# First logits of a graph attention layer: where the turned one-hots are made, and how many groups of rows are buffered

## The diff under test

The one-hots are no longer made edge by edge and then turned. ScalarE copies the column of node numbers to bf16 (`lob`), two groups ahead. TensorE multiplies that column, broadcast over 128 columns as the weights, by the identity, so that every partition of a PSUM tile holds the line of 128 numbers (`psL`, two tiles of two banks each; before, one such tile for the turning). VectorE compares `psL` with each partition's number and writes the turned one-hots in bf16 itself; ScalarE's copy of 1024 elements a partition is gone. VectorE makes the comparison for the next group ahead of the present group's logits. `E.lane` holds the partition's number modulo 64. The rows have eight buffers in place of four, and the loop takes eight groups an iteration.

```diff
--- before.py
+++ after.py
@@ -945,53 +945,56 @@
         def pst(name, shape):
             return banks(nc, st, name, shape)
 
-        rows = tmp("l0_rows", [P, U, GS, RS], F32)
-        oh = tmp("l0_oh", [P, 2, GS, 2, B], BF16)
+        UR = 8
+        rows = tmp("l0_rows", [P, UR, GS, RS], F32)
+        lob = tmp("l0_lob", [P, UR, GS], BF16)
         ohT = tmp("l0_ohT", [P, 2, GS, P], BF16)
         prod = tmp("l0_prod", [P, 2, GS, B], F32)
         dot = tmp("l0_dot", [P, 2, GS, H], F32)
-        psT = pst("l0_psT", [P, GS, P])
+        psL = [pst(f"l0_psL{k}", [P, GS, P]) for k in (0, 1)]
         psQ = [pst(f"l0_psQ{k}", [P, GS, P]) for k in (0, 1)]
-        s_in = [sem(f"l0_in{u}") for u in range(U)]
-        s_used, s_keys, s_oh, s_T, s_ohT, s_q, s_link = (
-            sem("l0_" + k) for k in ("used", "keys", "oh", "T", "ohT", "q", "link"))
-        n, rest = divmod(NT // GS, U)
+        s_in = [sem(f"l0_in{u}") for u in range(UR)]
+        s_used, s_keys, s_lo, s_L, s_ohT, s_q, s_link = (
+            sem("l0_" + k) for k in ("used", "keys", "lo", "L", "ohT", "q", "link"))
+        n, rest = divmod(NT // GS, UR)
+        assert rest >= 2
         ss = E.ss.rearrange("p (t f) -> p t f", f=RS)
 
         def at(it, u):
-            return bass.ds(it * (U * GS) + u * GS, GS)
+            return bass.ds(it * (UR * GS) + u * GS, GS)
 
         with nc.Block() as block:
             @block.sync
             def _(sp):
                 def load(it, u):
-                    sp.wait_ge(s_used, it * U + u + 1)
-                    sp.wait_ge(s_keys, it * U + u + 1)
+                    sp.wait_ge(s_used, it * UR + u + 1)
+                    sp.wait_ge(s_keys, it * UR + u + 1)
                     sp.dma_start(rows[:, u], ss[:, at(it, u), :]).then_inc(s_in[u], 16)
 
                 with sp.Fori(0, n) as it:
-                    for u in range(U):
+                    for u in range(UR):
                         load(it, u)
                 for u in range(rest):
                     load(n, u)
-                for u in range(U):
+                for u in range(UR):
                     sp.wait_ge(s_in[u], 16 * (n + (u < rest)))
 
             @block.tensor
             def _(pe):
-                def turned(par):
+                def lines(u):
                     for j in range(GS):
-                        last = twice(nc, psT[:, j], oh[:, par, j], E)
-                    last.then_inc(s_T, 1)
+                        last = nc.tensor.matmul(psL[u % 2][:, j], bc(lob[:, u, j:j + 1], [P, P]), E.identb[:, :],
+                                                start=True, stop=True)
+                    last.then_inc(s_L, 1)
 
                 def queries(it, u, blocks, final):
-                    par, g1 = u % 2, it * U + u + 1
+                    par, g1 = u % 2, it * UR + u + 1
                     if not final:
-                        pe.wait_ge(s_oh, g1 + 1)
+                        pe.wait_ge(s_lo, g1 + 1)
                         pe.wait_ge(s_ohT, g1)
-                        turned(1 - par)
-                    pe.wait_ge(s_ohT, g1)
-                    pe.wait_ge(s_used, g1 + U - 2)
+                        lines((u + 1) % UR)
+                    pe.wait_ge(s_ohT, g1 + 1)
+                    pe.wait_ge(s_used, g1 + UR - 2)
                     for j in range(GS):
                         nc.tensor.matmul(psQ[par][:, j, 0:B + H], ohT[:, par, j], E.qA[:, bass.ds(blocks[j], 1), :],
                                          start=(j % 4 == 0), stop=False)
@@ -1001,47 +1004,47 @@
                     last.then_inc(s_q, 1)
 
                 pe.sem_inc(s_q, 2)
-                pe.wait_ge(s_oh, 1)
-                turned(0)
+                pe.wait_ge(s_lo, 1)
+                lines(0)
                 with pe.Fori(0, n) as it:
-                    for u in range(U):
-                        queries(it, u, eight_blocks(nc, PE, E.blkS, it * U + u, E.NB), False)
+                    for u in range(UR):
+                        queries(it, u, eight_blocks(nc, PE, E.blkS, it * UR + u, E.NB), False)
                 for u in range(rest):
-                    queries(n, u, eight_blocks(nc, PE, E.blkS, n * U + u, E.NB), u == rest - 1)
+                    queries(n, u, eight_blocks(nc, PE, E.blkS, n * UR + u, E.NB), u == rest - 1)
 
             @block.scalar
             def _(act):
-                def copies(it, u):
-                    par, g1 = u % 2, it * U + u + 1
-                    act.wait_ge(s_T, g1)
-                    act.wait_ge(s_q, g1)
-                    nc.scalar.activation(ohT[:, par], psT[:, :, :], ACT.Copy).then_inc(s_ohT, 1)
+                def low(it, u):
                     act.wait_ge(s_in[u], 16 * it + 16)
+                    nc.scalar.activation(lob[:, u], rows[:, u, :, 2 * B + 1], ACT.Copy).then_inc(s_lo, 1)
+
+                def copies(it, u, ahead):
+                    if ahead:
+                        low(it + (u + 2) // UR, (u + 2) % UR)
                     nc.scalar.activation(E.keyS[:, at(it, u)], rows[:, u, :, 2 * B], ACT.Copy)
                     nc.scalar.activation(E.loS[:, at(it, u)], rows[:, u, :, 2 * B + 1], ACT.Copy).then_inc(s_keys, 1)
 
-                act.sem_inc(s_keys, U)
+                act.sem_inc(s_keys, UR)
+                for u in (0, 1):
+                    low(0, u)
                 with act.Fori(0, n) as it:
-                    for u in range(U):
-                        copies(it, u)
+                    for u in range(UR):
+                        copies(it, u, True)
                 for u in range(rest):
-                    copies(n, u)
+                    copies(n, u, u + 2 < rest)
 
             @block.vector
             def _(dve):
                 link = Link(dve, s_link)
 
-                def onehots(it, u):
-                    dve.wait_ge(s_in[u], 16 * it + 16)
-                    nc.vector.tensor_tensor(oh[:, u % 2], bc(E.iotab[:, None, None, :], [P, GS, 2, B]),
-                                            bc(rows[:, u, :, 2 * B + 1][:, :, None, None], [P, GS, 2, B]),
-                                            ALU.is_equal).then_inc(s_oh, 1)
-
-                def logits(it, u, ahead):
-                    par, g1 = u % 2, it * U + u + 1
+                def onehots(it, u, g1):
+                    dve.wait_ge(s_L, g1)
+                    nc.vector.tensor_scalar(ohT[:, u % 2], psL[u % 2], E.lane[:, 0:1], None, ALU.is_equal).then_inc(s_ohT, 1)
+
+                def logits(it, u, ahead=True):
+                    par, g1 = u % 2, it * UR + u + 1
                     if ahead:
-                        dve.wait_ge(s_T, g1)
-                        onehots(it + (u + 2) // U, (u + 2) % U)
+                        onehots(it, u + 1, g1 + 1)
                     dve.wait_ge(s_q, g1 + 2)
                     link(nc.vector.tensor_tensor(prod[:, par], rows[:, u, :, 0:B], psQ[par][:, :, 0:B], ALU.mult))
                     link(nc.vector.tensor_reduce(dot[:, par], prod[:, par].rearrange("p t (h j) -> p t h j", h=H),
@@ -1049,17 +1052,17 @@
                     nc.vector.tensor_tensor(E.lg0[:, at(it, u), :], dot[:, par], psQ[par][:, :, B:B + H],
                                             ALU.add).then_inc(s_used, 1)
 
-                dve.sem_inc(s_used, U)
-                for u in (0, 1):
-                    onehots(0, u)
+                dve.sem_inc(s_used, UR)
+                dve.sem_inc(s_ohT, 1)
+                onehots(0, 0, 1)
                 with dve.Fori(0, n) as it:
-                    link.loop(0, it, 2 * U)
-                    for u in range(U):
-                        logits(it, u, True)
-                    assert link.n == 2 * U, link.n
-                link.loop(0, n, 2 * U)
+                    link.loop(0, it, 2 * UR)
+                    for u in range(UR):
+                        logits(it, u)
+                    assert link.n == 2 * UR, link.n
+                link.loop(0, n, 2 * UR)
                 for u in range(rest):
-                    logits(n, u, False)
+                    logits(n, u, u + 1 < rest)
 
 
 def phase_softmax(nc, E, sem, n, lg, key, H, sums):
```

## The computation

```python
h_keys = jnp.einsum('nhd,hkd->nhk', x, Wk)
h_queries = jnp.einsum('nhd,hkd->nhk', x, Wq)
W_k = ssp(edge_attr @ wk1_w + wk1_b) @ wk2_w + wk2_b
keys_j = W_k[:, None, :] * h_keys[col] @ wkl_w + wkl_b
queries_i = h_queries[row]                                  # row: source node of the edge
qk = jnp.sum(queries_i * keys_j, -1) / jnp.sqrt(DK)         # the stage's logits
...                                                         # softmax over row, weighted sum, dense layers, second layer
```

## Baseline

| what | us |
|---|---|
| kernel, median of three runs (lowest to highest) | 3037.8 (3036.13 to 3038.94) |
| profiled execution: its own time | 3031.06 |
| profiled execution: span of the core | 3029.3 |
| first one-hots of the stage start | 1422.15 |
| last addition of logits starts | 1615.20 |

### Profiler output for the unedited kernel

One profiled execution on the slowest core, in us unless ns is written; L12 is line 12 of the kernel. 1 busy time (PEld: TensorE's weight loads), 2 busy tenths in 40 slices (PEclk: granted clock), 3 DMA queues, 4 the chain that ended last, 5 costly groups with the idle time before them and its releaser, 6 DMA issues. The chain is left out here.

```text
span 3029.3 us, 47141 instructions
## 1 busy us (share of the span) xinstructions
PE 1972.5 (65%) x12965; PEld 1360.3 (45%) x12966; DVE 1669.8 (55%) x3692; ACT 552.9 (18%) x1243; POOL 1310.7 (43%) x1330
## 2 busy tenths in 40 slices
PE   7757666665277777773774566440817456988998
PEld 3344344343144444442664555330716445865444
DVE  5667666666366666664886664334534666663000
ACT  4603323322011111111331002000000000012221
POOL 2107777777177777774000000577777760000000
PEclk9975555555577666665555885555555555569999
DMA  9961111111333333332551660562424351210000
GB/s 146 269 172 42 40 38 40 39 38 31 139 101 98 102 100 101 99 101 73 159 161 43 212 210 1 137 170 64 114 67 105 88 94 53 66 31 1 0 0 11
DMA packets 143000, 269.20 MB, mean 89 GB/s; under 512 B 50539, under 2 KB 57459, under 8 KB 142692
## 3 DMA queue, kind: packets, MB, share of 16 engines
q1 hardware_dynamic: 82276, 156.17, 18.5%
q0 software_dynamic: 50944, 90.02, 12.9%
q10 hardware_dynamic: 9728, 22.39, 2.0%
HBM read 176.44 MB, written 93.60 MB: 89 GB/s over the span
## 5 line engine op out<-in xcount | busy, mean ns | idle before, releaser
L1633 POOL DMA_INDIRECT y_g<-table,srcI x440 | 433.8, 986 | 236.9 <-issue 133.6
L920 POOL DMA_INDIRECT by_src<-payS,RS_row x440 | 435.4, 990 | 204.2 <-issue 137.1
L2656 POOL DMA_INDIRECT by_dst<-payD,RD_row x416 | 403.2, 969 | 192.1 <-issue 129.2
L1760 PE MATMUL y_ps<-rows,y_val 128*128 x1248 | 285.7, 420 | 61.8 <-DVE y_val L1893 60.9
L1760 PEld LDWEIGHTS y_ps<-rows,y_val 128*128 128x128 f32 x1248 | 272.0, 330 | 96.8 <-issue 96.8
L846 PE MATMUL psKV<-scratch,ohDT 128*128 x1320 | 180.9, 281 | 79.0 <-DVE payS L894 79.0
L1893 DVE SCALAR_TENSOR_TENSOR y_val<-y_nodes,keyD,y_lg 128x128 f32 x624 | 171.0, 347 | 108.6 <-issue 108.6
L846 PEld LDWEIGHTS psKV<-scratch,ohDT 128*128 128x128 bf16 x1320 | 135.8, 104 | 140.8 <-issue 105.5
L2081 PE MATMUL d_ps<-d_feat,w1T 128*128 x448 | 184.4, 558 | 5.9 <-ACT d_feat L2126 5.9
L1381 POOL MEMSET scratch<- 1x3200 f32 x1 | 2.8, 2757 | 400.2 <-POOLq L1228 400.2
L208 PE MATMUL RS_psP<-RS_ohlo,RS_ohhi 128*128 128x512 f16 x448 | 97.1, 387 | 82.2 <-DVE RS_ohlo L195 82.2
(11 more groups left out here) (569 smaller groups left out, 4095.9 us busy)
## 6 DMA issues: line engine op xcount, KB each, us to landing
by_src<-unset POOLq DMA_DIRECT2D x8, 3770.0 KB
l_rows<-by_src SPq DMA_DIRECT2D x58, 520.0 KB
a_rows<-by_src SPq DMA_DIRECT2D x58, 520.0 KB, 4.5
rows<-by_dst_h SPq DMA_DIRECT2D x78, 292.0 KB
by_dst_h<-y_g ACTq DMA_DIRECT2D x55, 292.0 KB, 2.2
RS_line<-line_src SPq DMA_DIRECT2D x57, 256.0 KB, 3.3
lineD<-line_dst SPq DMA_DIRECT2D x57, 256.0 KB, 3.4
y_line<-line_dst SPq DMA_DIRECT2D x57, 256.0 KB
```

The costliest lines, as they stand in the source:

```text
L920: nc.gpsimd.indirect_dma_start(out=E.ss_rows, out_offset=bass.IndirectOffsetOnAxis(ap=R.row[:, par, j:j + 1], axis=0), in_=pay[:, par, j, ...
L1633: nc.gpsimd.indirect_dma_start(out=g[:, par, j, :], out_offset=None, in_=E.table1, in_offset=bass.IndirectOffsetOnAxis(ap=E.srcI[:, i * GS ...
L1760: nc.tensor.matmul(psA[u][:, bass.ds(at[WIN + j], 1), 0:V], val[:, u, j], rows[:, u, bass.ds(at[j], 1), 0:V], start=False, stop=False)
L2656: nc.gpsimd.indirect_dma_start(out=E.sd_rows, out_offset=bass.IndirectOffsetOnAxis(ap=R.row[:, par, j:j + 1], axis=0), in_=pay[:, par, j, ...
```

## Measured

The kernel needs nearly the same time, 0.26% less.

The kernel takes 3030.69 us (3027.23 to 3033.14, 12 runs) against 3038.4 us before in the same runs: a ratio of 0.9974, with a 95% interval of 0.9967 to 0.9981. That is 7.9 us, and by the interval 5.8 to 10.0 us. In the profiled executions the stage, counted from the issue of its first load to the end of its last addition, went from 199.8 us (1418.66 to 1618.44) to 194.3 us (1422.23 to 1616.52). One profile of each kernel says 5.5 us; the rest of the span moves by several us either way between executions (2829.5 us in the profile before, 2836.2 after). The stage's last addition before the change starts at 1618.25 us; the one at 1615.20 is that of the group before the last.

A forecast was written before the change was run, and what follows sets the result against it. Loads set the pace before, near 3.29 us a group; with eight buffers TensorE would bound it at about 3.12 us. Over 57 groups that is 10 us less, start and end unchanged: 3028 us, range 3014 to 3036.

The forecast's parts named there:

- the forecast of 10 us: Stage of 58 groups: from 3.29 to about 3.12 us a group over 57 groups, 10 us less.
- Eight buffers take that wait away: Row loads: about 0.4 us of waiting in each group goes, as a load then has six groups of time.
- TensorE becomes the bound, at 3.1 us a group: Stage's groups: 2.44 us from spreading to queries' end plus idle issue make about 3.1 us, if granted clock stays 0.50.
- 0.65 to 0.73 us of idle issue: TensorE, ahead of each group: the cost of the register loads of block numbers, 0.65 to 0.73 us.
- The start and end of the stage, taken as unchanged: Stage outside its 57 counted groups: start and end assumed to take the same time as before.
- VectorE's comparison costs 1.27 us from PSUM: VectorE's comparison of 1024 elements a partition: estimated 1.27 us from PSUM against 1.23 us before.
- ScalarE's copy leaves a loop that is not the bound: ScalarE's 1024-element copy: its removal is from a loop that does not set the pace; no gain counted.
- The way to a slower kernel: TensorE's queries and VectorE's work alternate instead of overlapping: some 3.5 us a group, kernel 3050 us; chance of slower 0.08.

## Afterwards

### Why the prediction was right, and where its account was not

**The outcome.** It said 10 us faster, 3028 us, within 3014 to 3036. The kernel became faster by a ratio of 0.9974 (0.9967 to 0.9981), that is 7.9 us, to 3030.69 us. The stage of first logits, which alone was changed, accounts for 5.5 us of it in the two profiles (199.8 to 194.3 us, and 194.4 in another profile of the changed kernel). The difference between 5.5 and 7.9 us is open; a second timing gave 7.3 us, with an interval from 4.6, and in the five kernels made to test the account the time gained was at most 0.4 us above the stage's gain (each of these timings is uncertain by some 3 us). That the forecast of 10 us comes so near to 7.9 us is in part luck: in the stage, the only part that it counted, a little over half of it came.

**The main cause.** Before, VectorE began a group's one-hots from the rows themselves, some 3.7 us after the addition that freed their buffer, and idled about 0.4 us a group for the load. Now it compares lines of numbers that TensorE spreads over all partitions, and its own first use of the rows is the product, much later. With the new one-hots alone, at the old four buffers and four groups an iteration, the wait was gone, the stage took 194.5 us in place of 199.8, and the kernel became 4.2 us faster (1.5 to 7.0). The rows of a load had landed and their numbers were copied 1.7 us before TensorE wanted them.

**"Eight buffers take that wait away."** They do in the old order: with eight buffers, eight groups an iteration and the old one-hots, a group took 3.22 us, as in the changed kernel, and the stage 195.6 us. But this was not what the change lives on. With the new one-hots and eight groups an iteration, four buffers gave 191.2 us and eight 194.3. In the changed kernel the longer iteration gains 3.3 us of stage (194.5 to 191.2) and the further buffers give 3.1 us back, 2.5 us of it by sums in registers that TensorE's sequencer, which issues its instructions, does ahead of the spreading (35 of them in the stage in place of 7, at 0.09 us). The prediction credited the buffers and gave the new one-hots no part in taking the wait away; it failed to follow the new order to the first instruction that needs a load.

**"TensorE becomes the bound, at 3.1 us a group."** Right as to the engine. Its matmuls from spreading to the last query take 2.44 us in both kernels (1502.79 to 1505.23 after), at a granted clock of 0.50 in both. When the block numbers were left out, the load of 0.59 us into registers together with the address sums of the queries, the idle 0.65 us and more ahead of each spreading vanished, a group took VectorE's 2.85 us, and the stage 173.0 us. Of the two rows from which the prediction took 0.65 to 0.73 us of idle issue, the one with 0.65 names VectorE's one-hots as the releaser; the changed kernel then showed the same 0.65 us as issue alone. The size was off: a group takes 3.22 us, not 3.12. One group in eight takes 3.55 to 3.61 us, because TensorE stands idle for 1.11 to 1.17 us at its loop end, which adds 0.06 us to the mean (0.45 / 8); and the four groups behind it take 3.19 to 3.29 us, with an idle time of 0.74 to 0.78 us, which adds about 0.05 (0.1 x 4 / 8). Those two terms are the missed part: 10 us were forecast, from 0.17 us a group, where the profiles show 0.10.

**The start and end of the stage, taken as unchanged.** Nearly so: the 10th group's turning or spreading starts 32.6 us after the first load's issue in place of 33.2, and from the 57th to the stage's end it is 10.5 us in both. So the stage's 5.5 us are 47 groups at 0.10 us and 0.6 us at the start.

**"VectorE's comparison costs 1.27 us from PSUM."** It took 1.283 us. The Trainium skill, "VectorE: DVE Perf Modes", section "Why PSUM operands drop a tier", says that PSUM has only one read port for VectorE, so that an operand from there runs at twice the base rate at most, and fp32 at the base rate. The trace agrees in direction: a comparison of the same form over 1024 bf16 elements a partition from SBUF takes 535 ns in a later stage of the same profile. The type differs there too, so that no run here tells the port from the type.

**"ScalarE's copy leaves a loop that is not the bound."** Right: the old one-hots with eight buffers kept that copy of 1.02 us and ran at the same 3.22 us a group as the changed kernel.

**The way to a slower kernel,** that comparing and querying alternate instead of overlapping, did not come about: the queries of one group run while VectorE compares the next group's line (1503.60 to 1505.23 us and 1503.85 to 1505.13 us after the change).

### What to carry to other kernels

Where buffers are refilled by a load, count the time from the instruction that frees a buffer to the first instruction that needs its next contents. If that is shorter than the round trip (3.7 us here), moving the first use later does the same as more buffers; here either one sufficed, and both together were no better than the first. Then look for what bounds next before more is spent: here it was the instruction stream of TensorE, with 0.65 to 0.78 us idle a group around a register load of 0.59 us and some 0.45 us more at each loop end. Leaving out the block numbers, loads and address sums together, was worth 21 us of stage (194.3 to 173.0), four times what the change brought.

### What the runs showed of the hardware that was not expected

- A loop end costs time on the engine that sets the pace. With TensorE at the bound, groups take 3.55 to 3.60 us there and 3.09 to 3.19 elsewhere (new one-hots, four buffers), and eight groups an iteration in place of four gained 3.3 us of stage for seven loop ends fewer. With the block numbers left out, a group at a loop end took 3.26 to 3.34 us in place of 2.85, but there the loop end is VectorE's: it idles for 0.33 us of issue, while TensorE's own loop end falls into a wait. In the changed kernel TensorE's compare-and-branch takes 0.21 us when it goes back and 0.08 us when the loop is left; the rest of the 0.45 us is register sums around it. The Trainium skill, "Runtime: NRT & Kernel Launch", section "Instruction fetch mechanics", says that a taken branch breaks the sequential prefetch of instructions and, where its target lies outside the pages held, forces a fetch of it. No run here shows whether the 0.21 us hold such a fetch.
- Twice as many row buffers slowed TensorE's issue, with the old one-hots as with the new. With eight, the idle time ahead of the turning or spreading was 0.74 to 0.78 us in the four groups behind a loop end; with four buffers and the new one-hots it was 0.64 to 0.69 us. The trace shows one instruction more in just those groups, a register sum of 0.03 us that takes 0.09 us to the next instruction. By the code, the count that TensorE waits for there had been worked out one group earlier with four buffers, as the same number serves a later wait; with eight buffers the two numbers differ, until the last three groups of an iteration. This comes to 2.5 us in the stage.
